# State space scan: a quarter of the products of state and C on GpSimd, and two queues in another order

## The chip, the cores and the metric

The kernel runs on one core of one Trainium2 chip. The metric is the device time of one execution in microseconds (us), lower is better. The engines in the text are TensorE (PE), VectorE (DVE), ScalarE (ACT), GpSimd (POOL) and SyncE (SP). Each works through a queue of its own in order, and they wait for each other through semaphores.

## The reference

Four layers follow each other on an input of 4 x 512 tokens of 128 numbers: attention, a routed feed-forward layer, a state space layer and a second routed feed-forward layer. The change touches the state space layer alone. For each of the four sequences (b), 256 inner channels (d) and 16 states (n) it computes

```python
def step(h, inputs):
    d_t, b_t, c_t, xt = inputs
    dA = jnp.exp(d_t[..., None] * A)
    h = dA * h + (d_t * xt)[..., None] * b_t[:, None, :]
    y_t = jnp.einsum('bn,bdn->bd', c_t, h)
    return (h, y_t)
...
y = jnp.swapaxes(ys, 0, 1) + D * x_in
return y @ W_out
```

where `d_t` is a softplus of a projection, `xt` comes from a gate and a convolution with four taps, and `b_t`, `c_t` are projections to 16 states.

## The kernel before, in words

The function `state_space` turns the recurrence over time into scans. One **step** i is one state n of one sequence b, i = 16 b + n, so there are 64 steps; the 16 steps of one sequence are called a block here. The 256 channels are two halves of 128 partitions, and the 512 positions lie along the row, so every large operand of a step is 128 x 1024. A step consists of

- TensorE: `spread_b` and `spread_c` copy row n of B and of C to all 128 partitions of the PSUM banks `p_b` and `p_c` (one bank each). Both are bf16 matrix products against a picking matrix.
- ScalarE: `copy_b` moves `p_b` to one of four buffers of `b_all` in SBUF. It also computes `decay`, two Exp of one half each, into PSUM (two buffers).
- GpSimd: `inflow` = dx times the B row (four buffers, the constant `AHEAD`).
- VectorE: the scan `state` = decay * state + inflow (three buffers), and then, one step late, `see(i)`: `seen` = state times the C row read from `p_c` (two buffers).
- TensorE: the output product, `seen` of both halves times `w_out`, added up in the bank `p_out` over the 16 steps.

Between these steps lies the preparation of the next sequence ("side work"). Tables give the steps n at which each engine does a piece of it. TensorE: transposes at n=0, the B and C projection ("bc") at 1, gate at 2 and 3, delta at 4 and 5, x at 6 and 7, the convolution in four pieces at 8 to 11. They share one PSUM bank (`misc`), so that each waits until the one before it was read. ScalarE: `tokens_turned` at 3, `bc_first` at 4, `gate_in` at 5 and 6 with a Silu at 6, `sizes` at 7 and 8, `softs` (Exp and Ln) at 10, `convolved` at 12 and 14. Silu, Exp and Ln have a table load ahead of them where the table changes. VectorE: `bc_rest_of` at 3 (it waits for `bc_first`), `bc_second` at 4, `bc_third` at 5, `gated` at 8 and 9, `rates` at 11, and `residual` at 14. GpSimd: the normalised tokens of the sequence after next at 10, and `dx` after 15.

At the end of a block TensorE's last product is copied by ScalarE at n=2 of the next block (`result`), and only then may TensorE begin the new sum in `p_out` with the skip term, which stands ahead of all else of its step n=0.

Nothing reorders the queues: the order in which the loops are written is the order of execution. At a step TensorE waits for `seen` of that step, spreads the next C row, does side work, does the output product, and spreads one B row, six steps ahead. ScalarE copies the B row of two steps ahead, and then computes decay. VectorE does scan i, side work, `see(i-1)`.

## Time and profile before

| | us |
|---|---|
| median of 3 runs | 803.37 |
| lowest and highest | 799.28, 804.53 |
| the profiled execution, its own time | 801.14 |
| its span, first to last instruction | 799.3 |
| VectorE busy in the span | 554.8 |
| the scans of the state space layer, first start to last end | 381.43 to 624.50 |

The profiled execution lies between the lowest and the median run. Its span is 1.8 us shorter than its time. Starts are in us from the span's start. TensorE's granted clock is in the windows view as a share of full speed: 1.00 is 2.4 GHz and 0.50 is 1.2 GHz. In a row of the timeline, the square bracket holds the time for which the engine sat idle before, and the instruction that ended it.

### The profile page before, as it was taken

To read this page: it belongs to the slowest core of one execution; us is meant where nothing else is said; L and a number is where in the kernel's file an instruction comes from. 1 tells how busy PE (TensorE), PEld (TensorE's weight loads), DVE (VectorE), ACT (ScalarE), POOL (GpSimd) and SP (SyncE) were. 2 spreads that over 40 slices of the span, in tenths; PEclk is the share of its full clock that TensorE was granted. 3 is DMA by queue.
4 is the path that set the end of the run, shared out by engine and by line. 5 is a ranking of instruction groups with operands and counts; after the bars stand their busy time and mean duration, and the time that the engine had idled before them with its cause. 6 is when DMAs were issued, how large, how long until landed. Compare 5 with 4: busy or idle time off the path is not lost. (4 is left out here: it accounts for less than half of the span.)

```text
span 799.3 us, 11177 instructions
## 1 busy us (share of the span) xinstructions
PE 597.7 (75%) x3709; PEld 375.5 (47%) x3709; DVE 554.8 (69%) x901; ACT 383.3 (48%) x722; POOL 354.3 (44%) x251
## 2 busy tenths in 40 slices
PE   2379999999975298828488888888876555888881
PEld 0136556555635298713133333333322254887770
DVE  7586687777705645445699999999999766454443
ACT  3035666656662043328377677578554112333332
POOL 6213050320000267732647757756775003777771
PEclk9998999999995589968599999999999855999996
DMA  3713031130002511220000000000000070111115
GB/s 91 239 45 118 3 122 39 56 108 2 3 1 85 215 37 49 47 64 0 0 0 1 0 0 1 0 0 1 0 1 0 20 270 16 47 46 46 46 46 169
DMA packets 34525, 40.69 MB, mean 51 GB/s; under 512 B 3888, under 2 KB 29808, under 8 KB 34352
## 3 DMA queue, kind: packets, MB, share of 16 engines
q1 hardware_dynamic: 29632, 30.74, 11.5%
q0 software_dynamic: 4608, 9.19, 4.3%
q8 instruction: 24, 0.39, 0.2%
q10 hardware_dynamic: 240, 0.20, 0.1%
q14 instruction: 21, 0.17, 0.1%
HBM read 20.12 MB, written 7.21 MB: 34 GB/s over the span
## 5 line engine op out<-in xcount | busy, mean ns | idle before, releaser
L1323 POOL TENSOR_TENSOR m_inflow<-m_dx,m_b_all 128x1024 f32<-128x1024 f32 x64 | 149.6, 2352 | 58.5 <-ACT m_b_all L1402 58.2
L1288 DVE TENSOR_TENSOR_SCAN m_state<-m_decay,m_inflow 128x1024 f32<-128x1024 f32 x64 | 145.8, 2280 | 10.4 <-ACT m_decay L1431 7.3
L987 POOL DMA_INDIRECT f_xs<-f_tokens,f_token x62 | 66.8, 1077 | 182.7 <-DVE f_token L868 164.4
L351 DVE TENSOR_REDUCE a_row_max<-a_mx 128x2 f32<-128x256 f32 (+3 forms) x128 | 102.3, 820 | 45.9 <-PE a_mx L636 45.5
L492 ACT ACTIVATE a_probs<-a_st 128x512 f32<-128x512 f32 x160 | 91.8, 596 | 69.9 <-PE a_st L608 67.9
L1539 PE MATMUL m_out<-m_seen,pack_later_f 128*128 128x512 f32 x256 | 123.6, 607 | 0.0
L1431 ACT ACTIVATE m_decay<-m_rate,m_a_neg 128x511 f32<-128x511 f32 x128 | 83.5, 689 | 3.4 <-DVE m_state L1288 3.4
L1001 POOL DMA_INDIRECT f_pair_y<-f_y,f_pair x62 | 68.4, 1103 | 30.9 <-ACT f_y L959 19.6
L898 DVE TENSOR_TENSOR f_hid<-f_sg,f_p_u 128x384 f32<-128x384 f32 x62 | 34.4, 554 | 68.6 <-PE f_p_u L1064 68.6
L634 PE MATMUL a_mx<-a_KA,a_QA 96*128 96x128 bf16 (+3 forms) x256 | 66.7, 314 | 16.2 <-DMA a_QA<-a_parts 12.1
L1277 DVE TENSOR_TENSOR m_seen<-m_state,m_c 128x1024 f32<-128x1024 f32 x64 | 76.7, 1198 | 0.7 <-PE m_c L1495 0.5
L1539 PEld LDWEIGHTS m_out<-m_seen,pack_later_f 128*128 128x128 f32 x256 | 49.3, 195 | 50.1 <-issue 48.7
L606 PE MATMUL a_st<-a_QA,a_KA 99*128 99x512 bf16 (+3 forms) x256 | 66.4, 304 | 7.3 <-ACT a_probs L492 7.1
L1402 ACT COPY m_b_all<-m_b 128x512 f32<-128x512 f32 x64 | 37.3, 583 | 69.4 <-PE m_b L1490 69.4
L891 DVE COPY f_w_now<-f_w_all 128x1152 f32 x62 | 48.8, 788 | 23.9 <-issue 16.0
L1495 PE MATMUL m_c<-m_bc,pack_later_bf 96*128 96x512 bf16 x64 | 25.1, 393 | 44.9 <-DVE m_seen L1277 44.4
L1064 PE MATMUL f_p_g<-f_xsT,f_w_now 128*128 128x128 f32 x372 | 56.0, 290 | 0.0
L1064 PE MATMUL f_p_u<-f_xsT,f_w_now 128*128 128x128 f32 x372 | 54.2, 284 | 0.0
L1073 PE MATMUL f_p_y<-f_w_now,f_hid 128*128 128x128 f32 x372 | 53.0, 279 | 0.9 <-ACT f_y L959 0.9
L636 PE MATMUL a_mx<-pack_first_bf 128*128 128x128 bf16 x256 | 53.3, 227 | 0.0
L235 POOL TENSOR_TENSOR a_rest<-a_feat,a_parts 128x512 f32<-128x512 f32 x12 | 14.4, 1199 | 86.7 <-DVE a_parts L341 86.7
L947 ACT COPY f_xsT<-f_p_turn 128x128 f32<-128x128 f32 x62 | 16.4, 265 | 71.3 <-PE f_p_turn L1053 71.3
(209 smaller groups left out, 1055.0 us busy)
## 6 DMA issues: line engine op xcount, KB each, us to landing
f_w_all<-in_f_w SPq DMA_DIRECT2D x16, 576.0 KB, 7.5
a_QA<-a_parts SPq DMA_DIRECT2D x44, 128.0 KB
a_KA<-a_parts SPq DMA_DIRECT2D x44, 128.0 KB
f_back<-f_pair_y SPq DMA_DIRECT2D x12, 256.0 KB, 4.0
f_tokens<-f_xn SPq DMA_DIRECT2D x8, 256.0 KB, 2.3
pack_later_bf<-in_later_bf SPq DMA_DIRECT2D x1, 1056.0 KB, 7.5
x_sb<-in_x SPq DMA_DIRECT2D x4, 256.0 KB, 4.6
out<-x_sb SPq DMA_DIRECT2D x4, 256.0 KB, 2.4
```

Of the source, the lines that this page charges most:

```text
L351: nc.vector.reduce_max(row_max[:, q % 2, r, 2 * p:2 * p + 2], mx[:, m % 2, :, 0:P * (r + 1)], AX_X).then_inc(mx_read, 1)
L492: nc.scalar.activation(dst, src, ACT.Exp).then_inc(exp_done, 1)
L606: mm(out, KA[0:ROWS + 3, b % 2, h, j * P:(j + 1) * P], QA[0:ROWS + 3, b % 2, h, j * P:S], start=True, stop=False)
L634: mm(mx[:, m % 2, a, 0:P * (r + 1)], QA[0:ROWS, b % 2, h, tiles[r]], KA[0:ROWS, b % 2, h, 0:P * (r + 1)], start=True, stop=False)
L987: nc.gpsimd.indirect_dma_start(xs[:, s % RING, :], None, tokens, bass.IndirectOffsetOnAxis(ap=token[:, s:s + 1], axis=0)).then_inc(xs_in[s ...
L1001: nc.gpsimd.indirect_dma_start(pair_y, bass.IndirectOffsetOnAxis(ap=pair[:, s:s + 1], axis=0), y[:, s % RING, :], None).then_inc(y_out[s % ...
L1064: last = mm(to[:, k, c:c + P], w_now[:, r, w0 + c:w0 + c + P], xsT[:, k, :], start=True, stop=True)
L1277: nc.vector.tensor_tensor(seen[:, i % 2, :, :], state[:, i % 3, :, :], p_c[:].rearrange("p (o t) -> p o t", o=1) .broadcast_to([P, HALVES, ...
L1288: nc.vector.tensor_tensor_scan(state[:, i % 3, :, :].rearrange("p h t -> p (h t)"), decay[:, i % 2, :, :].rearrange("p h t -> p (h t)"), i ...
L1323: nc.gpsimd.tensor_tensor(inflow[:, k, :, :], dx[:, b % 2, :, :], b_all[:, k, :] .rearrange("p (o t) -> p o t", o=1) .broadcast_to([P, HAL ...
L1431: last = nc.scalar.activation(decay[:, i % 2, half, 1:], rate[:, b % 2, half, 1:], ACT.Exp, scale=a_neg[:, half, n:n + 1])
L1539: last = mm(p_out[:], w_out[:, half, :], seen[:, i % 2, half, :], start=False, stop=(n == DS - 1 and half == HALVES - 1))
```

## The change

1. In the steps i with i % 4 == 1 (n = 1, 5, 9, 13; 16 of the 64) GpSimd computes `seen` instead of VectorE, into a buffer of its own, `seen_pool`. GpSimd does so just ahead of the inflow four steps later. Since it reads SBUF, the C row of such a step goes through ScalarE: `copy_c` puts it in `c_all` (two buffers). TensorE spreads it into the bank `p_b`, in one sequence with the B rows (`ROWS_SPREAD`): ..., b(i), c(i), b(i+1), ... Each row waits until the one before it was copied (`row_ready`).
2. The state has four buffers in place of three. The scan waits for whoever read the state four steps ago (`read_by`).
3. TensorE no longer waits for anything at a GpSimd step, and does that step's output product in the step behind, right after the product of that step itself.
4. TensorE spreads the rows that a step brings (up to five steps ahead, before: six) at the head of the step, ahead of side work and output product.
5. ScalarE computes decay i first, and copies the row(s) of step i+2 behind it.
6. The normalised tokens of sequence 1 on VectorE stand ahead of the first `rates`, before: right ahead of the first scan.

```diff
-            dve.wait_ge(consts_ready, 4)
+            normalise(nc.vector, 1)
+            dve.wait_ge(consts_ready, 4)
             rates(0)
             dve.wait_ge(xc_ready, HALVES)
             nc.vector.memset(decay[:, :, :, 0:1], 0.0).then_inc(zeros_ready, 1)
-            normalise(nc.vector, 1)
...
-                if i >= 3:
-                    dve.wait_ge(seen_ready, i - 2)
+                if i >= STATES:
+                    dve.wait_ge(*read_by(i - STATES))
...
-                if i:
+                if i and not on_pool(i - 1):
                     see(i - 1)
...
+            def see(i):
+                k = pool_steps(i)
+                pool.wait_ge(state_ready, i + 1)
+                pool.wait_ge(row_ready, row_turn("c", i) + 1)
+                if k:
+                    pool.wait_ge(out_psum, out_after([j for j in range(i) if on_pool(j)][-1]))
+                nc.gpsimd.tensor_tensor(seen_pool[:], state[:, i % STATES, :, :],
...
+                if i >= AHEAD and on_pool(i - AHEAD):
+                    see(i - AHEAD)
+                pool.wait_ge(row_ready, row_turn("b", i) + 1)
...
             for i in range(N_STEPS):
                 b, n = divmod(i, DS)
-                if i + COPY_LEAD < N_STEPS:
-                    copy_b(i + COPY_LEAD)
...
                 last.then_inc(decay_ready, 1)
+                if i + COPY_LEAD < N_STEPS:
+                    copy_b(i + COPY_LEAD)
...
-                pe.wait_ge(seen_ready, i + 1)
-                if i + 1 < N_STEPS:
-                    spread_c(i + 1)
+                if not on_pool(i):
+                    pe.wait_ge(*read_by(i))
+                    following = i + 2 if on_pool(i + 1) else i + 1
+                    if following < N_STEPS:
+                        spread_c(following)
+                while spread < len(ROWS_SPREAD) and ROWS_SPREAD[spread][1] < i + B_LEAD:
+                    spread_row(spread)
+                    spread += 1
...
-                while spread < min(i + B_LEAD + 1, N_STEPS):
-                    spread_b(spread)
-                    spread += 1
+                if not on_pool(i):
+                    product(i, seen[:, (i - pool_steps(i)) % 2, :, :])
+                    if i and on_pool(i - 1):
+                        pe.wait_ge(*read_by(i - 1))
+                        product(i - 1, seen_pool)
```

**TensorE, steps 3 to 6.** `m_c` is a C row and `m_b` a row for ScalarE, `m_misc` side work (here gate and delta), `m_out` an output product. Before, each step reads C row, side work, product, B row:

```order
L1495 MATMUL m_c<-m_bc,pack_later_bf 128x512 [waits m_seen_ready]
L1467 MATMUL m_misc<-m_xnT,pack_later_f 128x512 [waits m_xnT_ready,m_gate_copied]
L1539 MATMUL m_out<-m_seen,pack_later_f 128x512 x2
L1490 MATMUL m_b<-m_bc,pack_later_bf 128x512 [waits m_b_ready]
L1495 MATMUL m_c<-m_bc,pack_later_bf 128x512 [waits m_seen_ready]
L1467 MATMUL m_misc<-m_xnT,pack_later_f 128x512 [waits m_xnT_ready,m_size_ready]
L1539 MATMUL m_out<-m_seen,pack_later_f 128x512 x2
```

Now, from the head of step 4 on:

```order
L1562 MATMUL m_c<-m_bc,pack_later_bf 128x512 [waits m_seen_ready]
L1557 MATMUL m_b<-m_bc,pack_later_bf 128x512 [waits m_row_ready] x2
L1532 MATMUL m_misc<-m_xnT,pack_later_f 128x512 [waits m_xnT_ready,m_gate_copied]
L1568 MATMUL m_out<-m_seen,pack_later_f 128x512 x2
L1557 MATMUL m_b<-m_bc,pack_later_bf 128x512 [waits m_row_ready]
L1532 MATMUL m_misc<-m_xnT,pack_later_f 128x512 [waits m_xnT_ready,m_size_ready]
L1562 MATMUL m_c<-m_bc,pack_later_bf 128x512 [waits m_seen_ready]
L1557 MATMUL m_b<-m_bc,pack_later_bf 128x512 [waits m_row_ready]
L1532 MATMUL m_misc<-m_xnT,pack_later_f 128x512 [waits m_xnT_ready,m_size_ready]
L1568 MATMUL m_out<-m_seen,pack_later_f 128x512 x2
L1568 MATMUL m_out<-m_seen_pool,pack_later_f 128x512 [waits m_seen_pool_ready]
L1568 MATMUL m_out<-m_seen_pool,pack_later_f 128x512
```

The `x2` are rows b(9) and c(9): the second waits until ScalarE has copied the first, and side work and product stand behind it. Step 5 has no product, and step 6 has two.

**ScalarE, steps 6 to 8.** `m_b_all` and `m_c_all` are row copies, `m_rate` and `m_size` are `sizes`. Before:

```order
L1360 ACT_TABLE_LOAD
L1360 ACTIVATE m_gate<-m_gate 128x1024 [waits m_gate_copied]
L1402 COPY m_b_all<-m_b 128x512 [waits m_inflow_ready,m_b_psum]
L1431 ACT_TABLE_LOAD
L1431 ACTIVATE m_decay<-m_rate,m_a_neg 128x511 [waits m_state_ready]
L1431 ACTIVATE m_decay<-m_rate,m_a_neg 128x511
L1367 ACTIVATE m_rate<-m_misc,pack_later_f 128x512 [waits m_misc_full]
L1371 ACTIVATE m_size<-m_misc,pack_later_f 128x512 [waits m_soft_ready]
L1402 COPY m_b_all<-m_b 128x512 [waits m_inflow_ready,m_b_psum]
```

Now:

```order
L1417 ACT_TABLE_LOAD
L1417 ACTIVATE m_gate<-m_gate 128x1024 [waits m_gate_copied]
L1494 ACT_TABLE_LOAD
L1494 ACTIVATE m_decay<-m_rate,m_a_neg 128x511 [waits m_state_ready]
L1494 ACTIVATE m_decay<-m_rate,m_a_neg 128x511
L1459 COPY m_b_all<-m_b 128x512 [waits m_inflow_ready,m_row_psum]
L1467 COPY m_c_all<-m_b 128x512 [waits m_seen_pool_ready,m_row_psum]
L1424 ACTIVATE m_rate<-m_misc,pack_later_f 128x512 [waits m_misc_full]
L1428 ACTIVATE m_size<-m_misc,pack_later_f 128x512 [waits m_soft_ready]
L1494 ACTIVATE m_decay<-m_rate,m_a_neg 128x511 [waits m_state_ready]
```

The copy moved behind the decay, and in front of `sizes` there now stand the copies of b(9) and c(9).

## Rows read from the trace of the kernel before

**Rows 1.** Windows: stretch, length, busy (x) PE, PEld, DVE, ACT, POOL; clock.

```profile
410.00:620.00 210.00, 174.45 (x459) 71.42 (x458) 204.56 (x135) 142.63 (x220) 141.94 (x66) 1.00 0.00 1
```

**Rows 2.** Waits of VectorE, 379 to 630: total, times, longest.

```profile
DVE m_state L1288 <- ACT m_decay L1431: 7.3, 1, 7.3
DVE m_bc_rest L1220 <- ACT m_bc L1350: 2.9, 3, 1.0
```

**Rows 3.** The page's groups of instructions: busy, mean ns, idle before.

```profile
L1323 POOL TENSOR_TENSOR m_inflow<-m_dx,m_b_all 128x1024 f32<-128x1024 f32 x64 | 149.6, 2352 | 58.5 <-ACT m_b_all L1402 58.2
...
L1277 DVE TENSOR_TENSOR m_seen<-m_state,m_c 128x1024 f32<-128x1024 f32 x64 | 76.7, 1198 | 0.7 <-PE m_c L1495 0.5
```

**Rows 4.** Timeline, VectorE, last block: start, length, instruction.

```profile
600.64 1.19 DVE L1277 TENSOR_TENSOR m_seen<-m_state,m_c 128x1024 f32<-128x1024 f32 x1
...
601.75 2.27 DVE L1288 TENSOR_TENSOR_SCAN m_state<-m_decay,m_inflow 128x1024 f32<-128x1024 f32 x1
...
603.96 1.19 DVE L1277 TENSOR_TENSOR m_seen<-m_state,m_c 128x1024 f32<-128x1024 f32 x1
```

**Rows 5.** Timeline, first steps, and last a window with the clock.

```profile
374.42 7.09 DVE L1194 TENSOR_SCALAR m_xn<-x_sb,m_mv,m_rstd 128x128 f32<-128x128 f32 x3
...
376.78 9.24 POOL L1323 TENSOR_TENSOR m_inflow<-m_dx,m_b_all 128x1024 f32<-128x1024 f32 x4
...
381.43 4.46 DVE L1288 TENSOR_TENSOR_SCAN m_state<-m_decay,m_inflow 128x1024 f32<-128x1024 f32 x2
...
392.39 0.58 ACT L1402 COPY m_b_all<-m_b 128x512 f32<-128x512 f32 x1 [11.27 <-PE m_b L1490]
...
394.28 2.29 DVE L1288 TENSOR_TENSOR_SCAN m_state<-m_decay,m_inflow 128x1024 f32<-128x1024 f32 x1 [7.28 <-ACT m_decay L1431]
...
390.00:400.00 10.00, 5.83 (x10) 1.76 (x9) 5.60 (x3) 5.69 (x10) 6.94 (x3) 0.50 0.00 0
```

**Rows 6.** Timeline, scan 16 to the product of step 18.

```profile
449.92 2.28 DVE L1288 TENSOR_TENSOR_SCAN m_state<-m_decay,m_inflow 128x1024 f32<-128x1024 f32 x1
...
453.60 1.88 PE L1539 MATMUL m_out<-m_seen,pack_later_f 128*128 128x512 f32 x4
455.32 0.38 PE L1490 MATMUL m_b<-m_bc,pack_later_bf 96*128 96x512 bf16 x1
...
455.52 0.58 ACT L1396 COPY m_outT<-m_out 128x512 f32<-128x512 f32 x1 [1.31 <-PE m_out L1539]
...
460.86 1.02 PE L1467 MATMUL m_misc<-m_xnT,pack_later_f 128*96 128x512 f32 x2
...
462.56 0.58 ACT L1350 CAST m_bc<-m_misc 96x512 bf16<-96x512 f32 x1
463.17 0.69 DVE L1220 TENSOR_TENSOR m_bc_rest<-m_misc,m_bc 96x512 f32<-96x512 f32 x1 [1.02 <-ACT m_bc L1350]
...
463.77 1.21 DVE L1277 TENSOR_TENSOR m_seen<-m_state,m_c 128x1024 f32<-128x1024 f32 x1
```

**Rows 7.** Timeline, table load ahead of Silu, decay 23, scan 24.

```profile
471.02 1.28 ACT L1360 ACT_TABLE_LOAD   x1
...
475.15 1.30 ACT L1431 ACTIVATE m_decay<-m_rate,m_a_neg 128x511 f32<-128x511 f32 x2
...
479.86 2.28 DVE L1288 TENSOR_TENSOR_SCAN m_state<-m_decay,m_inflow 128x1024 f32<-128x1024 f32 x1
```

**Rows 8.** Timeline, `softs` at n=10, scan 27, scan 32.

```profile
485.51 1.05 ACT L1377 ACTIVATE m_size<-m_size 128x1024 f32<-128x1024 f32 x1
...
492.10 2.29 DVE L1288 TENSOR_TENSOR_SCAN m_state<-m_decay,m_inflow 128x1024 f32<-128x1024 f32 x1 [1.02 <-POOL m_inflow L1323]
...
510.94 2.28 DVE L1288 TENSOR_TENSOR_SCAN m_state<-m_decay,m_inflow 128x1024 f32<-128x1024 f32 x1
```

**Rows 9.** Timeline, the cast at n=4 in blocks 0 and 1.

```profile
404.64 2.42 DVE L1225 CAST m_bc_mid<-m_bc_rest 96x512 bf16<-96x512 f32 x1
...
467.10 0.40 DVE L1225 CAST m_bc_mid<-m_bc_rest 96x512 bf16<-96x512 f32 x1
```

90 lines of the change are left out of this document (66 added, 24 removed).

## The prediction, made before the changed kernel ran

> **What bounds the kernel now.** I read the windows first. In the 210 us from 410 to 620 VectorE is busy for 204.6, or 97%, GpSimd for 68% and ScalarE for 68% [rows 1]. The groups say what a move costs: a product of state and C takes VectorE 1198 ns, and GpSimd's inflow, the same shape from SBUF, 2352 ns [rows 3]. The waits of VectorE tell where it is not the bound: once 7.3 us for decay, and three times about 1 us ahead of `bc_rest` [rows 2]. Last I read the timeline for what each engine does just ahead of an instruction of VectorE, since a faster VectorE meets these as its next limits. In the quiet last block a product takes 1.11 us of the queue from start to start and a scan 2.21, so a step is 3.32 [rows 4].
>
> **The naive sum.** 16 products leave VectorE: 16 x 1.11 = 17.8 us. The wait of 7.3 us goes, and of the tokens' 7.09 us (row of 374.42, VectorE beside a busy GpSimd) about 2 lie on the path, since inflow 0 is ready at 379.1 and scan 0 starts at 381.43 [rows 5]. That makes 27 us, so 774. It holds only if decay, rows and side work arrive earlier too. I stepped the written order of the queues with the durations of the rows, and they don't.
>
> **The start.** Before, ScalarE stood 11.27 us in a row copy, because TensorE spread b(4) behind the whole step 0, at half clock (0.50 in the window) [rows 5]. Now b(4) is at the step's head. Scan 0 starts at 379.5, scan 1 at 381.8, product 0 at 384.0, scan 2 at 385.1. Decay 3 waits for the copy of b(4), which TensorE brings behind product 0 (385.2 + 0.6 for c(2) + 0.6): copy until 386.9, scan 3 at 388.2. Then `bc_rest` needs TensorE's transposes (1.0, as one projection), product 0 (3.6 at half clock, twice 1.8), b(6) and the bc projection (1.9 at half clock), and ScalarE's cast: it starts at 396.5 and not at 400.7, as before. The gain up to the end of product 2 is 4.2 us. The 7.3 us are gone, but 6 of them turn into a wait for `bc_rest`.
>
> **The turn of a block** (here from the end of scan 16, 452.20, to the end of product 18, 463.77 + 1.21 = 464.98: 12.8 us [rows 6]). Product 15 on TensorE ended 3.3 us after scan 16. Now product 13 is done late, behind product 14, 1.7 us more (453.60 to 455.32 is what a product holds TensorE [rows 6]), of which some is free: it ends at 4.65. The copy to `outT` 0.6, skip term 1.8, c(18) and b(21) 0.4: 7.7. Copy of b(21), c(21) and its copy on ScalarE, transposes: `tokens_turned` ends at 9.95. Product 16 and b(22) hold TensorE until 11.0, then the bc projection 1.02 [rows 6]. ScalarE's decay 20 and copy of b(22) end at 11.8; cast 12.05 to 12.65, `bc_rest` 12.7, against 10.97 before. VectorE would be there at about 9 to 10. Product 18 ends at 14.4: **+1.6**, where the product less should have given -1.1.
>
> **Steps 18 to 24** (from the end of product 18 to the start of scan 24: 479.86 - 464.98 = 14.9 [rows 6, 7]). TensorE does products 18 and 17 one behind the other, so gate's second half starts 0.2 to 0.5 after product 19 on VectorE is done, behind c(20) and b(24). From the end of product 19: rows and projection 1.5, copy 0.6, table load 1.28, Silu 1.05 (as the Exp of the same shape), table load 1.28, decay 1.30 [rows 7, 8] and hand-overs, 7.1 in all. VectorE needs 6.2 for the same stretch (scan, `bc_third`, product, scan), 7.5 before. So decay 23 sets scan 23: 0.4 is left of the 1.1. Then comes the worst place. TensorE has spread b(25) in step 20 and waits for its copy, which stands behind Silu and decay 23 on ScalarE, before it may spread c(25); delta's first half stands behind that. From the end of decay 23: copy 0.6, c(25) 0.4, delta and hand-overs 0.9, `sizes` 1.3 (two operations of decay's size), decay 1.3: 4.5 us to scan 24. It was 479.86 - 476.45 = 3.4 [rows 7]. The total is 16.4.
> I add 0.6 for GpSimd's part in VectorE's cast at n=4: it took 2.42 us in block 0 and 0.40 in block 1 [rows 9]; in the first case an inflow ran at the same time. GpSimd is busier now and is in inflow 23 at that moment, so I expect 1.4 more there, of which decay 23 hides more than half. It makes 17.0, **+2.1**.
> The Trainium skill (SBUF — State Buffer, Who interferes with whom) states that VectorE's two-port modes and GpSimd lock each other out for a whole instruction. By that rule the cast waits for the end of the inflow, and the trace agrees (2.42 us). If the rule did not hold here, the block would cost 0.6 less.
>
> **Steps 24 to 27** (479.86 to 492.10, 12.24 [rows 7, 8]). Decay 24 ends with the start of scan 24. Then copy of b(26) 0.6, `sizes` 1.25, the x projection that waits for it 0.9, products 22 and 21 3.4, c(24) and b(28) 0.6, copy 0.6: 7.4. `softs` started 5.65 after scan 24 before [rows 7, 8]. Exp 1.05, table load 1.28, Ln 1.05, table load, decay: 6.05 more. Scan 27 comes at 13.45: **+1.2**.
>
> **Steps 27 to 32** (492.10 to 510.94, 18.84 [rows 8]). TensorE stood in c(29) until 0.6 after scan 27, some 4 us idle. Then it has four convolution pieces and products 24, 26, 25 ahead of c(28), 11.7 us, and VectorE stands 2 us ahead of product 28. Two products less give 2.2, this takes 2.1, the convolved tokens and `dx` come 1 later: 20.25, **+1.2** with hand-overs of 0.2.
>
> **The sum.** Per whole block 1.6 + 2.1 + 1.2 + 1.2 = 6.1; for blocks 1 and 2 together +12. Block 0 has no turn, and its cast was slow before already: 0.2 + 1.2 + 1.2 = +2.6. Block 3 has no side work: four products less (-4.4), but GpSimd does `dx`, inflow, the product of step 45 and another inflow in a row, 4 x 2.35, and scan 49 comes 1.4 late: -3.0. With the start: -4.2 + 2.6 + 12 - 3.0 = **+7.4**, on 801.1, the profiled execution's own time: 808.5. The median of the runs shown is 2.2 higher; I give 809. Operations themselves cost little: 16 copies of 0.58 us on ScalarE (9.3, in its idle third), as many rows on TensorE as before, 16 x 2.35 = 37.6 on GpSimd, which then is busy for 47.0 + 2.35 + 3.1 = 52.5 of a block of 61 to 67. What costs is that one bank, `p_b`, now carries rows for two readers, so that TensorE waits for ScalarE ahead of side work that ScalarE itself needs.
>
> **Unknown costs.** GpSimd's product of state and C isn't in the trace. Bounds: 1.2 (VectorE's) and 2.35 (inflow's, same engine and shape); I take 2.35. Scans and products on VectorE beside it: the scan took 2.27 to 2.29 beside a busy and an idle GpSimd, so nothing. The clock in the waits: between nothing and the rival below.
>
> **Rivals.**
> *The naive sum holds,* 774. For it speaks VectorE's 97%. Against it, that scan 27 already waited 1.02 in each block [rows 8] and decay 23 was done just when VectorE came. Chance 0.12.
> *Half of it:* TensorE and ScalarE settle into a rhythm in which only the two table loads bite, or full clock comes back early in the start. Midway between 774 and 808.5, at 791. Chance 0.20.
> *GpSimd sets the pace at the turn:* if `dx` comes 2 to 3 us later than I have it, because the convolution slips, each turn shifts by that: +7.5, 816. For it speaks that between `dx` and inflow 17 it has no gap. It decides when the second half of the convolution ends later than scan 30. Chance 0.10.
> *TensorE's clock falls in the new waits,* slower than before: it now stands idle about 3 us ahead of c(25) and 4 us ahead of c(29), and after the idle start its clock was 0.50, that is 1.2 GHz, over the whole window from 390 to 400 [rows 5]. Falls it in one gap per block, some 12 us of its work take twice as long, of which VectorE feels about half: 3 x 6 = +18, so 826. It decides as soon as a window behind such a wait shows less than 1.00. Chance 0.10.
> The Trainium skill (TensorE: Matmul & The Clock Gate, Why this matters for your kernels) advises against idle gaps between matmul bursts for that reason. By it this rival is to be taken seriously; the trace shows the fall in the start alone.
> *My schedule,* 801 to 816 with its middle at 808.5: chance 0.48.
>
> **Range and chances.** 786 to 823 leaves out the naive sum (0.12) and the upper half of the clock's case. About 1%, or 8 us, is what a measurement can tell from no change. Faster by more: 0.12 of the naive sum and 0.12 of the half: 0.24. Within 1%: 0.08 of the half and 0.26 of my schedule: 0.34. Slower: 0.22 of my schedule and the two others: 0.42. The likeliest case's own range is 801 to 816.
>
> **What the changed profile would show.** Right: VectorE's busy time down by about 19 us plus 7 for the tokens, its share in the blocks down to some 85%; waits of the scan for decay at steps n=7, 8 and 11, of `bc_rest` 3 to 6 us long, of product n=12 for its C row; TensorE's row products waiting for ScalarE's copies, longest ahead of c(n=9) and c(n=13); blocks 1 and 2 at 66 to 67 us from scan 16 to 32 and 32 to 48 against 61.0, the last one shorter than before. Wrong: blocks of 57 us with VectorE still at 97% (then rows and copies arrive early enough, and my error is in TensorE's backlog), or a clock under 1.00 after 405.

## The result, and the profile of the changed kernel

| | before | changed |
|---|---|---|
| median, us | 803.31 (4 runs) | 832.18 (4 runs) |
| lowest and highest | 799.28, 804.53 | 829.99, 834.57 |
| ratio to before, with its 95% interval | | 1.0376 (1.0348 to 1.0405) |
| profiled execution, its own time | 801.14 | 829.99 |
| state space layer, first scan to last residual | 381.43 to 630.93 | 379.48 to 659.89 |

The kernel became slower by 29 us, nearly four times the 7.4 us of the forecast's sum, and its 832.2 us lie outside the range of 786 to 823. All of it is in the state space layer. The groups of the changed kernel's page, in the columns of [rows 3]:

```profile
L1377 POOL TENSOR_TENSOR m_inflow<-m_dx,m_b_all 128x1024 f32<-128x1024 f32 x64 | 149.6, 2352 | 55.0 <-ACT m_b_all L1459 51.6
...
L1329 DVE TENSOR_TENSOR_SCAN m_state<-m_decay,m_inflow 128x1024 f32<-128x1024 f32 x64 | 145.5, 2282 | 20.5 <-issue 10.9
...
L1318 DVE TENSOR_TENSOR m_seen<-m_state,m_c 128x1024 f32<-128x1024 f32 x48 | 58.0, 1208 | 13.1 <-PE m_c L1562 12.4
```

The 16 products left VectorE, 76.7 us became 58.0, and no kind of instruction in these rows got slower. What grew is idle time: 13.1 us ahead of the products against 0.7. The waits of VectorE between 375 and 665 name who was waited for (total, times, longest):

```profile
DVE m_seen L1318 <- PE m_c L1562: 12.4, 8, 2.6
DVE m_state L1329 <- issue: 10.9, 8, 1.7
DVE x_sb L1282 <- PE m_misc L1526: 10.8, 3, 7.0
DVE m_bc_rest L1259 <- ACT m_bc L1407: 10.6, 3, 4.6
DVE m_state L1329 <- ACT m_decay L1494: 7.4, 5, 5.2
```

Two of the five are TensorE itself, at line 1562 (a C row) and line 1526 (the residual's transposes). The windows, with the columns of [rows 1], show what became of TensorE's clock:

```profile
410.00:620.00 210.00, 169.53 (x397) 69.84 (x398) 167.69 (x103) 130.54 (x202) 149.47 (x70) 0.90 0.00 0
...
498.00:502.00 4.00, 1.34 (x3) 0.78 (x4) 2.33 (x2) 3.29 (x6) 2.72 (x2) 0.58 0.00 0
502.00:506.00 4.00, 4.00 (x7) 1.70 (x6) 4.00 (x4) 1.09 (x2) 1.03 (x1) 0.56 0.00 0
```

The same 210 us had a clock of 1.00 before [rows 1]. Now it is 0.90 on average and between 1.2 and 2.4 GHz in these two windows, close to the lower level, 0.50. The timeline shows what TensorE did ahead of that, on both sides of step 27, the stretch of [rows 8]:

```profile
497.50 1.28 ACT L1494 ACT_TABLE_LOAD   x1
498.79 1.30 ACT L1494 ACTIVATE m_decay<-m_rate,m_a_neg 128x511 f32<-128x511 f32 x2
500.03 0.57 ACT L1459 COPY m_b_all<-m_b 128x512 f32<-128x512 f32 x1
500.18 2.29 DVE L1329 TENSOR_TENSOR_SCAN m_state<-m_decay,m_inflow 128x1024 f32<-128x1024 f32 x1 [1.67 <-issue]
...
500.66 0.61 PE L1557 MATMUL m_b<-m_bc,pack_later_bf 96*128 96x512 bf16 x1 [3.69 <-ACT m_b_all L1459]
...
501.06 3.62 PE L1542 MATMUL m_misc<-m_xi,m_taps 128*128 128x512 f32 x4
...
504.47 2.38 PE L1568 MATMUL m_out<-m_seen,pack_later_f 128*128 128x512 f32 x4
...
506.92 1.88 PE L1542 MATMUL m_misc<-m_xi,m_taps 128*128 128x512 f32 x4
...
509.11 1.22 DVE L1318 TENSOR_TENSOR m_seen<-m_state,m_c 128x1024 f32<-128x1024 f32 x1 [1.67 <-PE m_c L1562]
...
515.30 1.22 DVE L1318 TENSOR_TENSOR m_seen<-m_state,m_c 128x1024 f32<-128x1024 f32 x1 [2.22 <-PE m_c L1562]
```

TensorE stood 3.69 us in front of c(29), because b(29) had to be copied first, and that copy stands behind Ln, a table load and decay 27 on ScalarE. Then it came back with a slow clock: a piece of the convolution took 3.62 us, and the next one, at full clock, 1.88. The output product behind the first took 2.38. The wait of 1.67 us put down to "issue" ends 0.09 after decay 27 does: it is a wait for decay. The same gap of 3.69 us stands in every whole block (at 425.75, 496.97 and 572.26), and further gaps of 2.52 at 464.86 and 540.24, where TensorE waits for a product of VectorE. There are shorter ones too, of 2.32 or 2.33 us (at 406.11, 476.98 and 552.37) and of 2.16 (at 522.74 and 597.93), and the clock fell behind each of them. Two of the windows behind them:

```profile
482.00:486.00 4.00, 4.00 (x7) 1.43 (x7) 2.75 (x2) 2.88 (x5) 1.81 (x1) 0.62 0.00 0
...
526.00:530.00 4.00, 4.00 (x6) 1.54 (x5) 4.00 (x3) 1.43 (x3) 4.00 (x3) 0.58 0.00 0
```

So the blocks 0 to 2 have three or four such falls each, and not one.

### The profile page after: what moved, and what is told of

The parts are those of the page before. It is cut to its first block and busy times, and to the rows that moved or that the text cites. A ratio compares the mean times of both kernels' runs of the same rounds, so it can differ in the third digit from the quotient of the medians.

```text
span 828.2 us, 11207 instructions
## 1 busy us (share of the span) xinstructions
PE 613.5 (74%) x3709; PEld 381.5 (46%) x3709; DVE 541.9 (65%) x885; ACT 394.6 (48%) x738; POOL 391.8 (47%) x267
## 5 line engine op out<-in xcount | busy, mean ns | idle before, releaser
L1329 DVE TENSOR_TENSOR_SCAN m_state<-m_decay,m_inflow 128x1024 f32<-128x1024 f32 x64 | 145.5, 2282 | 20.5 <-issue 10.9
L493 ACT ACTIVATE a_probs<-a_st 128x512 f32<-128x512 f32 x160 | 91.8, 596 | 70.1 <-PE a_st L609 68.2
L1568 PE MATMUL m_out<-m_seen,pack_later_f 128*128 128x512 f32 x192 | 100.2, 648 | 0.0
L1318 DVE TENSOR_TENSOR m_seen<-m_state,m_c 128x1024 f32<-128x1024 f32 x48 | 58.0, 1208 | 13.1 <-PE m_c L1562 12.4
L892 DVE COPY f_w_now<-f_w_all 128x1152 f32 x62 | 49.1, 793 | 25.2 <-issue 16.4
L1568 PEld LDWEIGHTS m_out<-m_seen,pack_later_f 128*128 128x128 f32 x192 | 40.7, 214 | 45.8 <-issue 44.3
L1557 PE MATMUL m_b<-m_bc,pack_later_bf 96*128 96x512 bf16 x80 | 32.9, 412 | 28.2 <-ACT m_b_all L1459 27.5
L948 ACT COPY f_xsT<-f_p_turn 128x128 f32<-128x128 f32 x62 | 16.4, 265 | 72.1 <-PE f_p_turn L1054 72.1
```

The source lines that it names most:

```text
L493: nc.scalar.activation(dst, src, ACT.Exp).then_inc(exp_done, 1)
L1329: nc.vector.tensor_tensor_scan(state[:, i % STATES, :, :].rearrange("p h t -> p (h t)"), decay[:, i % 2, :, :].rearrange("p h t -> p (h t) ...
L1568: last = mm(p_out[:], w_out[:, half, :], seen_of[:, half, :], start=False, stop=(i % DS == DS - 1 and half == HALVES - 1))
```

## Experiments

The forecast's sum had the rows in it and left the clock out. Two theories stood from the start: the *rows* (what costs is that C rows go through the bank and the copies of the B rows) and the *clock* (TensorE comes out of its new gaps at half speed). *Contention* between GpSimd and VectorE in SBUF came third (the third theory where an expectation counts), GpSimd's *load* was to be excluded, and the *pair* of output products that TensorE now does in every fourth step came fourth. A block is the time from scan 0 to 16, 16 to 32, 32 to 48, and 48 to 63; the tail runs from the last scan's start to the last residual. The ratios compare each kernel with runs of the kernel before that were made beside it. Their medians lay between 800.6 and 802.8 us (803.3 in the first row), so a difference of two medians of this table can be off by some 2 us, and small ones are better read from the ratios. Blocks and tail come from one profiled execution each.

| kernel | median | ratio to before | blocks and tail |
|---|---|---|---|
| before | 803.3 | | 68.5, 61.0, 61.0, 50.3, 8.7 |
| changed | 832.2 | 1.038 (1.035 to 1.041) | 71.5, 73.8, 75.2, 47.8, 12.1 |
| new orders alone | 797.5 | 0.996 (0.994 to 0.998) | 62.5, 63.4, 62.8, 50.3, 8.7 |
| GpSimd's product alone | 837.3 | 1.045 (1.042 to 1.048) | 75.4, 72.1, 71.9, 51.1, 12.1 |
| start of it alone | 796.6 | 0.992 (0.989 to 0.996) | 64.9, 61.0, 61.0, 50.3, 8.7 |
| C row a step later | 820.9 | 1.024 (1.021 to 1.027) | 71.6, 69.8, 69.9, 47.5, 12.1 |
| zeros in the gaps | 816.3 | 1.018 (1.015 to 1.022) | 67.7, 69.9, 70.1, 46.8, 10.4 |
| no C rows | 809.6 | 1.009 (1.006 to 1.012) | 65.5, 66.7, 67.9, 48.0, 12.1 |
| no C rows, and zeros | 803.8 | 1.001 (0.999 to 1.004) | 64.5, 65.9, 64.8, 46.2, 10.4 |
| no C rows, narrow product | 806.9 | 1.005 (1.002 to 1.008) | 62.4, 65.9, 68.2, 48.2, 12.1 |
| last block alone, from step 48 | 794.1 | 0.991 (0.988 to 0.994) | 64.8, 61.0, 62.0, 47.6, 8.7 |

### The two halves of the change

New orders alone: nothing goes to GpSimd, all else is as changed.

```diff
         def on_pool(i):
-            return i % 4 == 1
+            return False
```

> The changed kernel with no step on GpSimd: VectorE does all 64 products, no C row passes through the bank of the B rows, ScalarE still computes decay ahead of the copies, TensorE still spreads B rows at the head of a step, the tokens of sequence 1 are still normalised early. Theory 1 (the C rows that share the B rows' bank and their waits, and what the clock and GpSimd add behind them, cause the loss): the kernel is faster than before by the start alone, 5 to 8 us, so 795 to 798, with blocks of 61 us. Rival (the new order of the two queues causes the loss, whoever does the product): blocks stay at 66 us or more and the kernel is slower than before, 815 or above.

797.51 us, ratio 0.9961 (0.9943 to 0.9979).

GpSimd's product alone: ScalarE copies rows ahead of decay, TensorE spreads them behind the output product, and the tokens stand where they stood.

```diff
                 b, n = divmod(i, DS)
+                if i + COPY_LEAD < N_STEPS:
+                    copy_b(i + COPY_LEAD)
...
                 last.then_inc(decay_ready, 1)
-                if i + COPY_LEAD < N_STEPS:
-                    copy_b(i + COPY_LEAD)
```

> The move to GpSimd alone: a quarter of the products on GpSimd, C rows of these steps through the bank of the B rows, four state buffers, but ScalarE copies rows ahead of decay, TensorE spreads rows behind the output product, and the tokens are normalised where they were. Theory 1: the shared bank costs as much or more in this order, since c(i) is only spread after a copy that waits for a product; slower than before, 820 to 850. Rival (the new order of the queues is at fault): near the naive sum without the start's gain, 785 to 795.

837.33 us, ratio 1.0448 (1.0416 to 1.0480). So GpSimd's product, with the rows and copies that it brings, is the whole loss, and the orders soften it by 5 us. With the old ones the wait moves, from C rows to decay. The row of VectorE's waits, from 375 to 665, that tells it:

```profile
DVE m_state L1329 <- ACT m_decay L1496: 32.9, 19, 7.3
```

What the new orders gain lies in the start. The kernel before with its two edits of the start (tokens ahead of `rates`, b(4) spread at the head of step 0):

```diff
+            normalise(nc.vector, 1)
             dve.wait_ge(consts_ready, 4)
...
             nc.vector.memset(decay[:, :, :, 0:1], 0.0).then_inc(zeros_ready, 1)
-            normalise(nc.vector, 1)
...
                     spread_c(i + 1)
+                if i == 0:
+                    spread_b(spread)
+                    spread += 1
```

> The kernel before with the start's part of the change alone: the tokens of sequence 1 are normalised ahead of the first rates, and in step 0 TensorE spreads b(4) ahead of the output product. All else as before. The first scan starts 2 us earlier, and the wait of 7.3 us for decay 2 goes, of which a wait for the next bc projection gives some back. 4 to 7 us less than before, 794 to 797; this would be faster than both kernels. Rival (the wait moves to the next hand-over in full): within 2 us of before.

796.58 us, ratio 0.9921 (0.9886 to 0.9957), and the middle blocks are exactly the 61.0 of before. With the new orders everywhere these are 63.4 and 62.8: the orders cost about 2 us in each middle block. (The expectation for the new orders alone had 61.)

### Rows and clock

The C row is spread one step later, away from the B row and from the side work that waits behind it.

```diff
-                while spread < len(ROWS_SPREAD) and ROWS_SPREAD[spread][1] < i + B_LEAD:
+                while (spread < len(ROWS_SPREAD) and ROWS_SPREAD[spread][1]
+                       + (ROWS_SPREAD[spread][0] == "c") < i + B_LEAD):
```

> The changed kernel, but TensorE spreads the C row of a GpSimd step one step later, in the step that waits for no product of VectorE: side work and output product of the step before no longer stand behind ScalarE's copy of the B row. Theory 1: the wait ahead of c(n=9) and c(n=13) then has only c and the next row behind it; decay 24 and the convolution come 1.5 to 3 us earlier, and with fewer gaps the clock falls less: 3 to 6 us per block, 815 to 822. Rival (the clock and GpSimd's part in VectorE's operations carry the loss): within 3 us of 832.

820.87 us: 11.3 of the 29 come back. The row of TensorE's wait for the copy of a B row, of the changed kernel and then of this one:

```profile
PE m_b L1557 <- ACT m_b_all L1459: 27.5, 20, 3.7
```

```profile
PE m_b L1557 <- ACT m_c_all L1467: 10.8, 16, 0.7
PE m_b L1557 <- ACT m_b_all L1459: 9.6, 13, 2.7
```

Sixteen short waits for the copies of the C rows are new (0.7 us in all before this edit), so the two rows together fall from 28.2 to 20.4 us. The clock of 400 to 640 rose from 0.91 to 0.94 with it, so this alone doesn't part the two theories. The next kernel leaves every wait and fills the gaps: products of zeros are added to the output's sum, 38 in each of the first three blocks (9 at n=2, 6 and 14 ahead of the C rows at n=4 and 8, 9 at n=14) and 14 in the last, 128 in all. The number per block in the expectation is a miscount.

```diff
+            def keep_busy(count):
+                for _ in range(count):
+                    mm(p_out[:], state_rows[rows, 0, :], nothing[rows, :], start=False, stop=False)
...
                 if not on_pool(i):
+                    keep_busy({2: 9, 14: 14 if b == B - 1 else 9}.get(n, 0) if b < B - 1 or n == 14 else 0)
                     pe.wait_ge(*read_by(i))
...
+                    if ROWS_SPREAD[spread][0] == "c" and b + 1 < B:
+                        keep_busy({4: 6, 8: 14}.get(n, 0))
                     spread_row(spread)
```

> The changed kernel with 52 extra matmuls per block that add zeros to the output sum (9 ahead of the wait at n=2, 6 and 14 ahead of the C rows spread at n=4 and n=8, 9 at n=14, 14 at the last block's n=14), placed where TensorE stood idle, and shorter than the gap. They change no result. Theory 2 (the fall of TensorE's clock in the new gaps costs most of what my schedule lacked, some 21 us): the clock stays at 1.00 in the blocks and the time falls by 10 to 20 us, to 812 to 822. Rival (the clock is a bystander, the waits for copies set the time): within 4 us of 832, with the clock at 1.00.

816.31 us. Work that computes nothing makes the kernel 15.9 us faster. Window and wait of it:

```profile
400.00:640.00 240.00, 210.12 (x594) 87.27 (x593) 207.87 (x128) 155.46 (x239) 182.13 (x83) 0.99 0.00 1
...
DVE m_seen L1319 <- PE m_c L1564: 7.5, 4, 2.5
```

TensorE does 141 matmuls more than in the changed kernel's same window (118 are products of zeros, the rest is the faster kernel's own work), is busy for 210.1 us where it was 190.6, and its clock is 0.99; the waits for C rows fall from 12.4 to 7.5. Work that computes nothing and changes no wait can help only through the clock, so the fall of the clock is a cause, shown. The 15.9 us are its effect with all that follows from it: an earlier TensorE also moves VectorE's small operations against GpSimd's, and in block 1 the cast and `bc_third` are held up 0.8 us less.

Both together, with fewer zeros since the gaps are shorter (2 and 6 at n=5 and 9):

```diff
-                        keep_busy({4: 6, 8: 14}.get(n, 0))
+                        keep_busy({5: 2, 9: 6}.get(n, 0))
```

> Both remedies at once on the changed kernel: C rows one step later (alone 11 us less) and matmuls of zeros in the gaps (alone 16 us less; 9 at n=2, 2 at n=5, 6 at n=9, 9 or 14 at n=14). If the clock's fall and the wait ahead of side work were two costs side by side, 27 less: 805. If the fall of the clock is mostly a consequence of the same gaps, the second adds little to the first: 812 to 816.

Its four runs are 814.54, 821.79, 828.61 and 829.71, too far apart to size the effect (ratio 1.0302, 1.0248 to 1.0356). The profiled one is the fastest and has blocks of 69.8, 68.7 and 68.6. Even that one is 9.5 us above the 805 at which both gains would stand side by side. So the two gains don't add up. That deferring the row closes part of the gap which the zeros had filled is the likely reason, and is not shown.

Next C rows are taken out altogether. GpSimd multiplies by a constant row of ones.

```diff
-            ROWS_SPREAD += [("b", i)] + ([("c", i)] if on_pool(i) else [])
+            ROWS_SPREAD += [("b", i)]
...
-                pool.wait_ge(row_ready, row_turn("c", i) + 1)
...
-                if on_pool(i):
-                    copy_c(i)
```

> The changed kernel without the C rows of the GpSimd steps: TensorE spreads B rows alone into the shared bank, ScalarE copies B rows alone, and GpSimd multiplies the state with a row of ones instead. C is thus left out of a quarter of the steps. The products on GpSimd, their place, the two products in a row on TensorE and both new orders stay. Theory 1 (the C rows in the bank and queue of the B rows are what costs): near orders_only less 3 to 4 us per block, 782 to 795, with the clock near 1.00. Rival (the second product in one step of TensorE and the late GpSimd product cost it): 810 or above.

809.6 us, 22.6 less than the changed kernel and 12.1 more than the new orders alone. That is far above the 782 to 795 that the theory of the rows expected: the rows are the larger part of the loss and not all of it. The edit takes out the row's matmul, its copy on ScalarE and its turn in the shared bank together, and the falls of the clock behind them, so it doesn't tell these apart. C rows in a bank of their own were not tried. Here the clock still falls, behind gaps of 2.5 us in which TensorE waits for VectorE's product of n=2 (461.52 to 464.04):

```profile
460.00:465.00 5.00, 2.48 (x9) 0.91 (x7) 3.90 (x4) 3.27 (x6) 5.00 (x4) 1.00 0.00 0
465.00:470.00 5.00, 5.00 (x9) 2.01 (x8) 4.93 (x4) 2.05 (x4) 4.58 (x2) 0.66 0.00 0
```

Two kernels went for what is left. In the first, nine zeros fill each of those gaps:

```diff
                 if not on_pool(i):
+                    keep_busy(9 if i % 4 == 2 else 0)
                     pe.wait_ge(*read_by(i))
```

> The kernel without C rows in the bank of the B rows (C left out of the GpSimd steps), and in addition nine products of zeros added into the output's sum ahead of the wait for seen at n = 2, 6, 10 and 14 of every block, so that TensorE's gaps of 2.5 us there are filled with work. It leaves out what the kernel without C rows leaves out. Known: without C rows 809.6, the clock at 0.66 to 0.75 in windows behind those gaps, blocks 1 and 2 of 66.7 and 67.9 us. If the rest of its loss is TensorE's clock: blocks of 62 to 63 us and 797 to 801. If it is the length of TensorE's queue or the waits at the turn: 807 to 811, for the zeros cost as much as they give.

803.81 us, clock 0.99 from 400 to 640: 5.8 of the 12.1 were the clock (0.75% of 1.28% by the ratios), short of the 797 to 801 that it would take for all. In the second, GpSimd's product covers 64 of 512 positions:

```diff
-                nc.gpsimd.tensor_tensor(seen_pool[:], state[:, i % STATES, :, :],
+                nc.gpsimd.tensor_tensor(seen_pool[:, :, 0:64], state[:, i % STATES, :, 0:64],
```

> The kernel without C rows in the bank of the B rows, and GpSimd's product on 64 of 512 positions (0.4 us instead of 2.3; the rest of its result is zero, and C is left out of these steps). Known: without C rows 809.6; the narrow product with C rows changed nothing. If, with the rows out of the way, GpSimd has become the limit at the turn of a block, where its product stands between two inflows: 797 to 803, blocks 1 and 2 of 62 to 64 us. If the rest is TensorE's clock and its queue: 808 to 811, blocks as without C rows.

806.85 us, 2.8 less, and the gain is in block 0 (65.5 to 62.4), not in the middle ones (66.7 and 67.9 to 65.9 and 68.2). So GpSimd's time is a small part at most, and the clock about half. Even the 2.8 us are not clear of noise, as the intervals of this kernel and of the one without C rows overlap (1.0018 to 1.0080 and 1.0057 to 1.0121).

### GpSimd's load, and contention

The same narrow product in the changed kernel, with its C rows:

> The changed kernel with GpSimd's product of state and C on 64 of 512 positions (some 0.4 us in place of 2.35); the rest of seen_pool stays zero, which is left out of the result. Copies, rows, waits and order are as in the changed kernel. Rival 4 (GpSimd's load of 16 x 2.35 us sets the pace): 10 us less or more, 822 or below, with VectorE's waits gone. Theory 1: GpSimd has slack and only its overlap with VectorE's small operations and the turn of a block get better, 2 to 6 us less, 826 to 830.

832.65 us, ratio 1.0374 (1.0336 to 1.0413), against 1.0376 for the changed one. GpSimd's products took 0.51 us here, and the middle blocks kept their length (73.8 and 75.4, before this edit 73.8 and 75.2). As long as the rows are in the way, the length of GpSimd's 16 products costs nothing.

Contention: the three operations that split B and C into bf16 pieces (`bc_mid` twice, then `bc_third`) on 8 of 512 columns, in the changed kernel and, as a control, in the one before.

```diff
-                nc.vector.tensor_copy(bc_mid[0:3 * QUAD, :], bc_rest[0:3 * QUAD, :])
+                nc.vector.tensor_copy(bc_mid[0:3 * QUAD, 0:8], bc_rest[0:3 * QUAD, 0:8])
```

> The changed kernel with the three small operations that split B and C into bf16 parts (cast, copy and subtraction at n=4 and n=5) done on 8 of 512 columns only: the middle and low parts of the other columns are left out. In the changed kernel they take 2.3 + 0.3 + 2.4 us per block, in the kernel before 1.1 + 0.3 + 0.7. Theory 3 (GpSimd's inflows and products, which now run at the same time, hold VectorE up there, and the time is on the path): 8 to 14 us less than 832, 818 to 824. Rival (decay 23 sets the end of that stretch anyway): 3 us less or none.

> The kernel before with the same three operations on 8 of 512 columns: the control for the run above. VectorE is the bound there and waits for little, so what it no longer does should be gained: 3 x 1.4 to 3 x 2.0, so 4 to 6 us, 795 to 797. If the control gains as much as the run above, the extra length of these operations in the changed kernel costs nothing.

829.92 (1.0335, 1.0295 to 1.0375) and 799.85 (0.9974, 0.9948 to 1.0000): 2 to 3 us less in both, where 8 to 14 and 4 to 6 were expected of the two. In the profiled executions the blocks of the changed kernel did not change at all (71.5, 73.8, 75.2), and those of the control became 0.4 to 0.5 shorter. The edit did not take the contention away. The timeline of the changed kernel, block 1:

```profile
464.74 6.96 POOL L1377 TENSOR_TENSOR m_inflow<-m_dx,m_b_all 128x1024 f32<-128x1024 f32 x3
...
469.45 2.53 DVE L1264 CAST m_bc_mid<-m_bc_rest 96x512 bf16<-96x512 f32 x1
...
475.11 2.35 POOL L1377 TENSOR_TENSOR m_inflow<-m_dx,m_b_all 128x1024 f32<-128x1024 f32 x1 [3.41 <-ACT m_b_all L1459]
...
475.78 2.22 DVE L1270 TENSOR_TENSOR m_bc<-m_bc_rest,m_bc_mid 32x512 bf16<-32x512 f32 x1
...
477.41 2.80 POOL L1359 TENSOR_TENSOR m_seen_pool<-m_state,m_c_all 128x1024 f32<-128x1024 f32 x1
```

and that of its version with 8 columns:

```profile
470.27 2.28 DVE L1264 CAST m_bc_mid<-m_bc_rest 96x8 bf16<-96x8 f32 x1
...
476.23 2.07 DVE L1270 TENSOR_TENSOR m_bc<-m_bc_rest,m_bc_mid 32x8 bf16<-32x8 f32 x1
```

A 64th of the data takes nearly as long: these are waits. With 8 columns each ends within 0.02 us of a GpSimd inflow's end (472.53 and 478.29), and with all columns 0.3 and 0.5 us behind it (471.70 and 477.46). In the control the same two took 0.14 and 0.37 us in blocks 1 and 2:

```profile
472.22 0.37 DVE L1231 TENSOR_TENSOR m_bc<-m_bc_rest,m_bc_mid 32x8 bf16<-32x8 f32 x1
```

Even that 0.37 is part wait: an inflow ended at 472.57, and beside none, in block 0, it took 0.16. So what contention costs on the path was not taken out by any run here. Its size as busy time is plain: in the middle blocks cast and `bc_third` took 0.40 and 0.68 us before, and in the kernel with the new orders alone 1.87 and 2.02 to 2.05. That is 2.8 us more per block where the block got longer by 1.8 to 2.4. VectorE's idle time in these two blocks fell at the same time, from 4.4 us to 2.7 in sum, and all its other operations together grew by 0.2 us. So the two held-up operations are the cost of the new orders there. The trace closes this account, though no run took the contention out. TensorE's clock fell once in each of these blocks too, behind gaps of 2.32 and 2.39 us, and cost nothing, since VectorE did not wait more for it.

The Trainium skill (SBUF — State Buffer, Who interferes with whom) states that a VectorE instruction with two inputs in SBUF contends with a GpSimd instruction that reads SBUF, and that whoever issues first gets the shared ports for the whole instruction. The trace agrees: `bc_third` has two such inputs and lasts until just behind the inflow's end, and the GpSimd product issued while it ran took 2.80 us for 2.35.

### The pair of output products

The output product of a GpSimd step is done four steps later, in the next GpSimd step, where TensorE had none; that of n=13 stays behind product 14.

```diff
-            if not on_pool(i):
-                out_order.append(("step", i))
-                if i and on_pool(i - 1):
-                    out_order.append(("step", i - 1))
+            out_order += [("step", j) for j in products_at(i)]
...
+        def products_at(i):
+            if on_pool(i):
+                return [i - 4] if i % DS > 4 else []
+            return [i, i - 1] if i % DS == 14 else [i]
```

> The changed kernel, but TensorE does the output product of a GpSimd step four steps later, in the next GpSimd step, which had none; only that of n=13 still comes behind product 14. No step but one per block has two products. Theory 4 (gap and burst on TensorE cost 4 to 8 us per block, partly through the clock): 815 to 822. Rival (the waits for row copies alone set the time): 828 to 833.

839.04 us, ratio 1.0457 (1.0412 to 1.0501): slower still. The waits, from 375 to 665, of GpSimd and of VectorE:

```profile
POOL m_seen_pool L1361 <- PE m_out L1570: 73.8, 9, 12.5
...
DVE m_state L1331 <- POOL m_inflow L1379: 28.9, 14, 3.6
```

The one buffer `seen_pool` is now read four steps later, GpSimd's next product waits for it up to 12.5 us, and the inflow behind that product waits with it. The edit put a new wait in the place of the pair. The same with the C row a step later, and the same without C rows:

> As smooth, with the C row of a GpSimd step spread one step later as in defer_c, which alone gave 820.9. Theory 4 together with theory 1: both gains add up, 803 to 811. Rival: no better than defer_c, 818 to 822.

> As no_c_rows (809.6; C left out of the GpSimd steps, a row of ones in its place), with the output products spread as in smooth. Theory 4: what is left of the loss goes, middle blocks of 59 to 62 us, 785 to 795. Rival (something else of the move costs the 7 us): within 3 us of 809.6.

824.51 (1.0287, 1.0256 to 1.0318) and 808.02 (1.0070, 1.0042 to 1.0097), against 820.87 and 809.6 with the pairs. None of the three is a clean test: they show that moving the product later buys nothing with one buffer, and leave open what the pair itself costs. A second buffer wasn't tried.

### How much goes to GpSimd, and where

Half as many steps, i % 8 == 1:

> The changed kernel with one step in eight on GpSimd (n = 1 and 9) and not one in four. The C rows then are spread at n=12 and n=4; the one at n=8, behind which TensorE stood 5 us, is gone. Were the cost in proportion to the number of such steps, it would lie midway between orders_only (797.5) and the changed kernel (832): 815. Theory 1 with the clock: what costs is a C row that meets the table loads of ScalarE at n=6 and n=10, so half of the steps takes away more than half: 806 to 812.

815.48 us, ratio 1.0153 (1.0122 to 1.0185). Against 797.5 with none and 832.2 with a quarter, an eighth costs 18 of 34.7 us: half the steps, half the loss. The expectation that half the steps take away more than half of it (806 to 812) missed. Neither amount that was run came for free in the middle blocks.

Only the last block gained (50.3 to 47.8), since it has no side work. So its steps 49, 53 and 57 alone go to GpSimd; the start is as in the kernel of the start alone, and the new orders hold from step 44.

```diff
-            return i % 4 == 1
+            return i in (49, 53, 57)
...
-                if i + COPY_LEAD < N_STEPS:
+                if i < LATE and i + COPY_LEAD < N_STEPS:
                     copy_b(i + COPY_LEAD)
...
                 last.then_inc(decay_ready, 1)
+                if i >= LATE and i + COPY_LEAD < N_STEPS:
+                    copy_b(i + COPY_LEAD)
...
+                if i == 0 or i >= LATE:
+                    spread = rows_up_to(spread, 4 if i == 0 else i + B_LEAD - 1)
```

> The kernel start_only with GpSimd's product in steps 49, 53 and 57 alone, in the last block, which has no side work; the new orders of ScalarE and TensorE hold from step 44 on and in step 0 for b(4) alone. If the move pays wherever VectorE alone is the bound, three products of 1.11 us are gained, less a wait at the block's turn: 2 to 3.5 us less than start_only, 793 to 795. Rival (the handover costs what it gains even there): 796 to 798.

796.81 us, ratio 0.9930 (0.9910 to 0.9950): the last block gained 2.9 and block 2 lost 5.2 against the kernel of the start alone. The switch at step 44 left TensorE a gap of 2.72 us, and then:

```profile
554.83 0.61 PE L1565 MATMUL m_c<-m_bc,pack_later_bf 96*128 96x512 bf16 x1 [2.72 <-DVE m_seen L1319]
...
556.00:560.00 4.00, 4.00 (x6) 1.69 (x5) 4.00 (x3) 1.30 (x2) 0.00 (x0) 0.50 0.00 0
```

With `LATE = 48` in place of 44, behind the side work:

> As last_block (796.8), but the new orders hold from step 48 on and not from 44, so that blocks 0 to 2 are those of start_only. last_block lost 5 us in steps 41 to 47 and won 3 in its last block. If it is the move alone that pays in a block without side work: 793 to 795, the fastest of all. Rival (the loss comes with the change of order at the turn of the block in any case): 796 to 799.

794.13 us (793.59 to 796.45), ratio 0.9910 (0.9879 to 0.9941). The clock at that place is 1.00 again:

```profile
545.00:560.00 15.00, 13.51 (x35) 5.83 (x34) 13.97 (x10) 9.45 (x15) 7.18 (x4) 1.00 0.00 0
```

Block 2 is back at 62.0, and the last one stays at 47.6. It is ahead of both kernels by 9 and 38 us. Of the 9, the start gives 6.7 (803.3 to 796.6). The 2.5 that the last block adds are 0.1% by the ratios, well inside the intervals: that the last block alone pays is seen in its own length (50.3 to 47.6) and not in the kernel's time.

## Why the prediction was wrong, step by step

Its own stretches, in the changed kernel's trace:

| step | forecast | measured | from |
|---|---|---|---|
| start, to the end of product 2 | -4.2 | -5.8 | 402.52 to 396.74 |
| rest of block 0 | +2.6 | +6.8 | 47.40 to 54.20 |
| turn of a block | +1.6 | +1.3 | 12.78 to 14.10 |
| steps 18 to 24 | +2.1 | +4.0 | 14.88 to 18.90 |
| steps 24 to 27 | +1.2 | +1.7 | 12.24 to 13.95 |
| steps 27 to 32 | +1.2 | +5.7 | 18.84 to 24.58 |
| block 1 in all | +6.1 | +12.8 | 61.02 to 73.82 |
| block 2 | +6.1 | +14.2 | 61.0 to 75.2 |
| block 3 | -3.0 | -2.5 | 50.3 to 47.8 |
| tail | 0 | +3.4 | 8.7 to 12.1 |

Start, rest of block 0, blocks 1 to 3 and tail make +28.9, and the profiled executions differ by 28.85.

**The step that failed** is the one under the unknown costs, "The clock in the waits: between nothing and the rival below": the sum took nothing. The forecast had named the very gap ("4 us ahead of c(29)") and gave its consequence a chance of 0.10. The clock fell in each such gap, and holding it up gave back 15.9 of the 21.5 us by which the sum was short, to 816.3. That is the upper end of what the schedule alone was given (801 to 816). The rival's price, +18 to 826, was near the 15.9, but not for its reason: it counted one fall per block that costs 6 us, where the trace has three or four per block. The 5.6 us that the zeros did not give back are not assigned one by one; below stand a cast that was held up longer than forecast and waits that had no term.

**Start.** Right: b(4) at the head of the step freed ScalarE, the wait of 7.28 us for decay 2 is gone, decay 3 cost one of 0.82, and 4.55 us came back as a wait of `bc_rest` (the forecast had 6).

```profile
388.08 2.29 DVE L1329 TENSOR_TENSOR_SCAN m_state<-m_decay,m_inflow 128x1024 f32<-128x1024 f32 x1 [0.82 <-ACT m_decay L1494]
...
394.93 0.69 DVE L1259 TENSOR_TENSOR m_bc_rest<-m_misc,m_bc 96x512 f32<-96x512 f32 x1 [4.55 <-ACT m_bc L1407]
```

The forecast had the clock at half up to there. It came back earlier, so that the bc projection took 1.02 us and not 1.9, and the gain is 1.6 larger.

**Turn of a block.** Right in size, though VectorE is late elsewhere than thought: `bc_rest` waits 2.17 us in block 1, and scan 17 waits 1.22 for its inflow, behind GpSimd's product of step 13.

**Steps 18 to 24.** Too small by 1.9. The forecast's chain has three links: to the end of product 19, from there to the end of decay 23 (7.1), and from there to scan 24 (4.5). The first took 4.1 before, so its own terms make 15.7 and not the 16.4 that it wrote; with the 0.6 for contention it had 17.0. Measured are 6.2, 7.3 and 5.4, together 18.9. The first link grew by 2.1, since the cast took 2.53 us in place of 0.40 and nothing hid that, where the forecast expected 1.4 more and over half of it hidden. The third is 0.9 longer than forecast, which is the clock: delta's first half, behind the gap at 476.98, took 1.92 us and its second half 1.02.

```profile
481.73 1.92 PE L1532 MATMUL m_misc<-m_xnT,pack_later_f 128*128 128x512 f32 x2
...
486.16 1.02 PE L1532 MATMUL m_misc<-m_xnT,pack_later_f 128*128 128x512 f32 x2
...
486.23 2.29 DVE L1329 TENSOR_TENSOR_SCAN m_state<-m_decay,m_inflow 128x1024 f32<-128x1024 f32 x1 [1.48 <-issue]
```

`bc_third` took 2.22 us in place of 0.68, for which no term stood; it held up scan 22, but scan 24 waits 1.48 us for its decay in any case.

**Steps 24 to 27.** Right within 0.5.

**Steps 27 to 32.** Product 28 waits 2.22 us for its C row, where the forecast said 2. But product 27 waits 1.67 as well and the residual 2.11 for its transposes, for which no term stood, and the convolution's piece and the output product behind it came at a reduced clock (3.62 us for 1.88, 2.38 for 1.88). The forecast's terms here make about +1.1, its 20.25 would be +1.4, and it used +1.2; that is small beside the +5.7.

```profile
520.84 0.69 DVE L1282 TENSOR_TENSOR x_sb<-m_misc,x_sb 128x512 f32<-128x512 f32 x1 [2.11 <-PE m_misc L1526]
```

**Block 0 after the start** has the same gap (425.75 to 429.44) and the same waits of 1.67 and 2.22 us behind it, and so the same miss. **Tail:** no term had it. Behind a gap of 3.54 us TensorE has three output products where there were two, and the first two come at a reduced clock; the third product and the clock cost about 1.7 us each:

```profile
651.22 0.39 PE L1562 MATMUL m_c<-m_bc,pack_later_bf 96*128 96x512 bf16 x1 [3.54 <-DVE m_seen L1318]
651.44 2.81 PE L1568 MATMUL m_out<-m_seen,pack_later_f 128*128 128x512 f32 x4
...
654.04 2.69 PE L1568 MATMUL m_out<-m_seen_pool,pack_later_f 128*128 128x512 f32 x4
656.58 1.88 PE L1568 MATMUL m_out<-m_seen,pack_later_f 128*128 128x512 f32 x4
```

**Right in its mechanism:** that the naive sum would not hold, that one bank with two readers makes TensorE wait ahead of ScalarE's own side work (taking C rows out, with their copies and the clock's falls behind them, gives 22.6 of the 34.7 us that GpSimd's product costs over the new orders), that scans and products of VectorE keep their time beside GpSimd's product (2282 and 1208 ns), that this product takes 2.35 us as the inflow does (2.44 on average, with three that began beside `bc_third`), and block 3. **The other rivals:** the naive sum and its half are out, no block is shorter but the last. GpSimd at the turn did not decide: VectorE waited for an inflow 2.2 us in all, and the narrow product changed nothing.

**What stays open:** without C rows and with the clock at 0.99, 6.3 us are left over the new orders alone (4.3 by the ratios), and of these 2 to 3 per middle block, where four products less should have given 4.4. The trace says where they stand: in block 1 VectorE waits 5.0 us more than with the new orders alone, mostly ahead of scans 17 and 27 (1.23 and 1.67) and of the residual (1.05), and its cast takes 1.7 longer. The narrow product explains 3 us in block 0 at most. The pair of output products and the contention are the candidates left; no run took out either cleanly.

## What to carry to other kernels

An operation that is taken off the busiest engine is free only if all it brings along (here a row matmul and a PSUM copy in two other queues) stays off the path of the next-latest engine. Here half of the amount cost half of the loss, and only the stretch without side work became shorter. Wherever a step-by-step schedule shows TensorE standing for 2 to 4 us between dense work, as it did here, put the half clock behind it into the sum as a term, not among the rivals. A test for it is cheap: fill the gap with products of zeros.

## What the runs showed of the hardware

- TensorE's granted clock fell within the layer after gaps of 2.5 us as well as 3.7 us (shares of 2.4 GHz): 0.66 in the window behind one of 2.52, 0.56 to 0.58 behind one of 3.69, 0.50 behind one of 2.72. In the changed kernel it also fell behind gaps of 2.33 and 2.16 us, to 0.62 and 0.58 in the windows above. Not every gap did it: one of 2.31 us at 474.23, without C rows, left 1.00 in the window behind it.
- A VectorE operation of 32 x 8 elements took 2.07 us beside a running GpSimd inflow, 0.37 at the end of one and 0.16 beside none. Shrinking such an operation did not shrink its wait. When it is issued decides: in the kernel before, the cast took 2.42 us when it came 0.22 us behind an inflow's start, and 0.40 when it came 0.24 us behind an inflow's end.
- 128 matmuls of zeros made the kernel faster by 15.9 of 832.2 us, 1.9%.
- The Trainium skill (TensorE: Matmul & The Clock Gate, Why this matters for your kernels) advises against idle gaps between bursts of matmuls. The traces agree with the advice: filling them gave back 15.9 us of this kernel.
